# A graph network layer on one core: 17 of 49 edge chunks' node rows fetched ahead, at the stage borders, a reordered destination pass, and written-out loops

## The chip, the cores and the metric

The kernel runs on one core of a Trainium2 chip. The metric is the device time of one execution in microseconds, the median over several runs. A core has five engines, each with its own instruction stream: PE (TensorE, matrix products), DVE (VectorE), ACT (ScalarE), POOL (GpSimd) and SP (SyncE). Here POOL issues all indirect DMAs (gathers and scatters by a list of row numbers) and SP all plain ones. The engines wait for each other only by semaphores.

## The reference

A graph has N = 50,000 nodes with rows x of D = 128 floats, and E = 25,000 edges from `src` to `dst` (sorted by `dst`), each with 128 floats. Two layers are computed, each followed by a layernorm over the 128 values of a row:

```python
def _sage_conv(x, src, dst, Wl, bl, Wr):            # three times, relu between
    msg = x[src]
    summed = segment_sum(msg, dst, num_segments=N_NODES)
    cnt = segment_sum(ones(E), dst, num_segments=N_NODES)
    mean = summed / maximum(cnt, 1.0)[:, None]
    return mean @ Wl.T + bl + x @ Wr.T

def _L1_gnn_ref(x, edges, ...):                     # 8 heads of 16
    q = (x @ Wq)[src]; k = (x @ Wk)[dst]; v_nodes = x @ Wv
    attn = einsum('ehd,ehd->eh', q, (k + edges @ Wek) * scale) @ W_exp
    attn = segment softmax of attn over src
    agg = segment_sum(attn * (v_nodes[dst] + edges @ Wev), src)
    return (v_nodes - agg) @ W_out

x = layernorm(x + three _sage_conv(x))
x = layernorm(x + _L1_gnn_ref(x, edge_attr))
```

Only nodes that are a destination have a mean other than zero; only nodes that are a source have an `agg` other than zero.

## The kernel before

Edges are worked on in NC = 49 chunks of CH = 512, nodes in NN = 98 chunks of 512; a chunk has TPC = 4 tiles of 128 rows. One indirect DMA moves one tile, so a chunk takes four. The stages follow each other in time:

- *sort* (0 to 160 us): DVE makes the row lists.
- *mean0, mean1, mean2* (160 to 1069.6): per edge chunk, POOL gathers rows into the ring GX of U = 8 chunks (L698). PE turns them (L908), in mean1 and mean2 applies a layer (L912), and ACT writes `hsrc` with its relu (L1087). DVE adds up rows of one destination with a scan (L1410: `flag` is zero where a new destination begins, and each scan starts from the last column of the one before). PE makes the product (L919), DVE divides by the counts (`mean_scale`, L1417), and SP stores the chunk in the table mean_product0, 1 or 2 (`prod_store`, L575). mean1 gathers from table 0 and mean2 from table 1, so each begins on POOL when the last store of the one before has landed. Beside this, mean1 and mean2 compute 49 *dense* node chunks each, as if no node had a mean: load (L557), three layers (L795, L874, L878, L894), sum (L1364), norm, store into x_prime (`x_store`, L564).
- *dst* (1069.6 to 1518.4): the nodes that are destinations are computed again, with their means: x rows into GX, turn (`chain_t`, L795), layers 1 to 3 (`chain_1`, `chain_2`, `chain_y`) with the three products loaded by SP (`pl_load`, L609, into PL, whose rows the profile calls hsrc), sum (L1359, L1362), norm (L1388), and an indirect *put* into x_prime by POOL (L765). Beside it the row list for attend is made: SP loads a chunk of numbers (`low_load`, L552), DVE a one-hot (`look_hot`, L1455), PE the look-up (`look_up`, L948), DVE the result (`look_take`, L1464 and L1471).
- *attend* (1518.4 to 2259.9): three gathers per edge chunk, attention, its rows into the table `attended`; beside it the 98 node chunks without attention.
- *rest* (2259.9 to 2538.1): attended rows are loaded by SP into XN (`rest_load`) and put into the output by POOL (L765).

The x rows at `dst` need no earlier result. So 25 of the 49 chunks, the even ones, are *parked*: POOL gathers them ahead of dst into `park`, a ring of PARKS = 4 chunks (L720, `parking(i)` is chunk 2i), SP stores them in the table x_at_dst (`park_store`, L583), and in dst SP loads them back into GX (`parked_load`, L622). Before mean1's first gather three stand, after chunk 7 three, then one after each of 13, 19, ... 43; mean2 has the same; the last stands behind mean2. The 24 odd chunks are gathered by POOL in dst (L750).

The order of work is written out by hand. `run` takes stages with a lead: at step s it emits, in the order of the list, each stage for chunk s + lead. It repeats eight steps in a loop on the engine (`Fori`), with what doesn't fill eight written out ahead and behind; the waits in the loop are against registers. `unrolled` does the same without a loop, and POOL uses it throughout. A ring slot is taken again when its last user has signalled, so a wait reads "after chunk c - 8".

## Time and profile before

| | us |
|---|---|
| median of 3 runs (lowest, highest) | 2539.97 (2539.64, 2544.5) |
| profiled execution | 2539.86 |
| its span, first to last instruction | 2538.1 |
| stages by POOL: mean0, mean1, mean2 | 260.8, 332.8, 315.9 |
| dst, attend, rest | 448.8, 741.5, 278.2 |
| busy: PE, DVE, ACT, POOL | 1743.3, 1716.6, 1139.1, 1755.0 |

POOL's busy time in the six stages is 197.5, 258.4, 245.3, 296.1, 562.2 and 193.1 us. A row of a time view is one instruction or a run of like ones: start, duration, engine, line, operation, output<-inputs, and in brackets how long the engine had been idle and what it waited for ("issue" is nothing that the profile shows). Groups give count, busy time, mean duration and the idle time ahead of them by what ended it.

### The profile page before, as it was taken

The numbers are of one execution on the slowest core, as the hardware profiler recorded it, in microseconds if no ns is written. First come the engines' busy times: TensorE is split into PE (matmuls) and PEld (weight loads), VectorE is DVE, ScalarE is ACT, GpSimd is POOL, SyncE is SP. The second block draws the span as 40 slices with busy tenths as digits, with TensorE's granted clock in tenths as the row PEclk, the third lists the DMA queues.
The fourth block names the chain that finished last, engine by engine and source line by source line (L and its number), as shares of the span: only waits on it lengthen the run. The fifth ranks groups of instructions, "written<-read, shape, count | busy, mean of one in ns | idle before, by whom it ended". The sixth has DMA issues, their size and how long they took to land.

```text
span 2538.1 us, 40507 instructions
## 1 busy us (share of the span) xinstructions
PE 1743.3 (69%) x9906; PEld 1246.3 (49%) x9906; DVE 1716.6 (68%) x5656; ACT 1139.1 (45%) x2655; POOL 1755.0 (69%) x1778
## 2 busy tenths in 40 slices
PE   4655666998878988867778756888878877860000
PEld 2325665666645665546656545555555555540000
DVE  7777887787757777756676644989888878870000
ACT  7961111555535555313333325767666666640000
POOL 0037777777777777717777777777777777766776
PEclk7558999999989999878899877999999999985555
DMA  0016766776767576565666624454555545433221
GB/s 23 1 49 151 168 163 164 211 213 178 220 179 206 169 225 194 158 159 147 168 175 167 190 85 135 154 156 152 148 150 156 143 145 152 141 95 114 90 90 51
DMA packets 374366, 370.40 MB, mean 146 GB/s; under 512 B 47379, under 2 KB 289950, under 8 KB 374210
## 3 DMA queue, kind: packets, MB, share of 16 engines
q1 hardware_dynamic: 317762, 259.71, 34.8%
q0 software_dynamic: 56448, 109.10, 16.8%
q14 instruction: 118, 0.97, 0.1%
q8 instruction: 38, 0.62, 0.1%
HBM read 239.45 MB, written 135.79 MB: 148 GB/s over the span
## 4 chain that ended last, share of the span: by engine, by line
POOL 38%; issue 19%; DVE 19%; PE 12%; DMA 5%; ACT 5%; DVEq 1%; SPq 0%; POOLq 0%; ACTq 0%
POOL GX L698 20%; POOL hsrc L698 6%; POOL out_dram L765 6%; POOL park L720 3%; PE bank L948 2%; DMA GX<-in_x_dram,col_i 2%; DVE stats L1372 2%; ACT normed L1042 2%; ACT normed L1043 2%; PE bank L874 2%; POOL x_prime L765 2%; PE bank L795 2%; PE bank L878 1%; DVE hsrc L1523 1%; PE bank L919 1%
## 5 line engine op out<-in xcount | busy, mean ns | idle before, releaser
L698 POOL DMA_INDIRECT GX<-mean_product,lookup x392 | 414.8, 1058 | 119.5 <-issue 118.6
L698 POOL DMA_INDIRECT GX<-in_x_dram,col_i x196 | 186.2, 950 | 210.6 <-issue 209.4
L874 PE MATMUL bank<-h,wt 128*128 128x512 f32 x588 | 308.9, 636 | 1.0 <-ACT h L1056 0.7
L1072 ACT ACTIVATE logv<-mv,eps 128x4 f32<-128x4 f32 x245 | 72.2, 295 | 486.5 <-DVE mv L1377 486.4
L765 POOL DMA_INDIRECT x_prime<-normed,col_i x196 | 197.0, 1005 | 118.9 <-DVE normed L1388 65.9
L765 POOL DMA_INDIRECT out_dram<-XN,col_i x196 | 193.1, 985 | 75.8 <-issue 49.0
L698 POOL DMA_INDIRECT GX<-in_edge_attr_dram,col_i x196 | 187.6, 957 | 61.7 <-issue 59.3
L698 POOL DMA_INDIRECT hsrc<-x_prime,lookup x196 | 188.9, 964 | 59.7 <-issue 59.7
L698 POOL DMA_INDIRECT hsrc<-x_prime,col_i x196 | 185.6, 947 | 59.7 <-issue 59.7
L1410 DVE TENSOR_TENSOR_SCAN seg<-flag,seg,hsrc 128x512 f32<-128x512 bf16 x98 | 126.4, 1290 | 120.2 <-ACT hsrc L1087 116.5
L894 PEld LDWEIGHTS bank<-wt,h 128*128 128x128 f32 x1176 | 151.8, 193 | 49.9 <-issue 48.0
L1167 ACT ACTIVATE normed<-bank,shift,rstd 128x128 f32<-128x128 f32 x392 | 147.7, 457 | 44.9 <-DVE shift L1568 44.9
L919 PE MATMUL bank<-wt,seg 128*128 128x128 f32 x1176 | 162.8, 283 | 7.0 <-DVE prod L1417 3.7
L795 PE MATMUL bank<-ident,hsrc 128*128 128x128 f32 x468 | 86.2, 316 | 113.4 <-DMA hsrc<-x_prime,lookup 47.5
L908 PE MATMUL bank<-ident,GX 128*128 128x128 f32 x588 | 96.2, 289 | 97.6 <-DMA GX<-mean_product,lookup 66.4
L1388 DVE TENSOR_SCALAR normed<-res,mv,rstd 128x128 f32<-128x128 f32 x588 | 161.2, 354 | 0.0
L795 PE MATMUL bank<-ident,XN 128*128 128x128 f32 x784 | 131.6, 295 | 39.3 <-DMA XN<-x_prime 23.8
L894 PE MATMUL bank<-wt,h 128*128 128x128 f32 x1176 | 156.1, 276 | 1.4 <-ACT h L1061 1.4
L919 PEld LDWEIGHTS bank<-wt,seg 128*128 128x128 f32 x1176 | 148.5, 198 | 13.8 <-DVE seg L1410 12.2
L795 PEld LDWEIGHTS bank<-ident,XN 128*128 128x128 f32 x784 | 102.5, 153 | 97.0 <-issue 92.0
L1023 PE MATMUL bank<-wt,hsrc 128*128 128x128 f32 x784 | 120.3, 303 | 33.7 <-ACT normed L1167 33.5
L1023 PEld LDWEIGHTS bank<-wt,hsrc 128*128 128x128 f32 x784 | 108.9, 214 | 70.2 <-issue 70.2
(219 smaller groups left out, 4621.9 us busy)
## 6 DMA issues: line engine op xcount, KB each, us to landing
mean_product<-prod SPq DMA_DIRECT2D x147, 256.0 KB
hsrc<-mean_product SPq DMA_DIRECT2D x147, 256.0 KB, 4.9
XN<-in_x_dram SPq DMA_DIRECT2D x98, 256.0 KB
x_prime<-normed SPq DMA_DIRECT2D x98, 256.0 KB, 3.3
XN<-x_prime SPq DMA_DIRECT2D x98, 256.0 KB
out_dram<-normed SPq DMA_DIRECT2D x98, 256.0 KB, 2.5
flag<-same_dst_row SPq DMA_DIRECT2D x147, 128.0 KB, 4.5
XN<-low_row SPq DMA_DIRECT2D x98, 128.0 KB
```

Source lines behind the costliest of these rows:

```text
L698: pool.indirect_dma_start(buf[:, c.slot(U), t, :], None, table, bass.IndirectOffsetOnAxis(ap=cols[:, at:at + 1], axis=0)).then_inc(sig.of( ...
L720: pool.indirect_dma_start(park[:, one.slot(PARKS), t, :], None, x, bass.IndirectOffsetOnAxis(ap=rows[:, at:at + 1], axis=0)).then_inc(park ...
L765: pool.indirect_dma_start(table, bass.IndirectOffsetOnAxis(ap=cols[:, at:at + 1], axis=0), rows[:, t, :], None, bounds_check=N - 1, oob_is ...
L795: return pe.transpose(dst, src, ident[0:src.shape[0], 0:src.shape[0]])
L874: last = pe.matmul(psum[:, :], wt[:, T_R[i], :], before[:, c.slot(2), :], start=True, stop=not dst_phase)
L894: last = pe.matmul(y[:, t * P:(t + 1) * P], h2[:, c.slot(2), t * P:(t + 1) * P], wt[:, T_R[2], :], start=False, stop=t == TPC - 1, skip_gr ...
L908: last = pe.matmul(psum[:, t * P:(t + 1) * P], GX[:, c.slot(U), t, 0:D], ident[:, :], is_transpose=True, start=t == 0, stop=c.phase == "me ...
L919: last = pe.matmul(bank[3 + c.slot(2)][:, t * P:(t + 1) * P], seg[:, c.slot(2), t * P:(t + 1) * P], wt[:, T_L[int(c.phase[-1])], :], start ...
L1023: last = pe.matmul(bank[6][:, t * P:(t + 1) * P], node_t[:, node.slot(4), t * P:(t + 1) * P], wt[:, T_OUT, :], start=True, stop=True)
L1167: last = act.activation(normed[:, node.slot(4), t, :], norm_rows(node)[:, t, :], ACT.Identity, bias=shift[:, s, t:t + 1], scale=rstd[:, s, ...
L1388: last = dve.tensor_scalar(normed[:, c.slot(4), t, :], norm_rows(c)[:, t, :], mv[:, s, t, 0:1], rstd[:, s, t:t + 1], ALU.subtract, ALU.mult)
L1410: dve.tensor_tensor_scan(seg[:, c.slot(2), :], flag[:, c.slot(4), :], rows, seg[:, before.slot(2), CH - 1:CH], ALU.mult, ALU.add).then_inc ...
```

## The change

1. `run` is gone; SP, PE, ACT and DVE use `unrolled` in each stage, with constants in the waits.
2. 17 chunks are parked, the even ones from 0 to 32. In mean1 three stand at the border and one each after chunks 20 and 36; in mean2 six at the border and one each after 20 and 36; four stand behind mean2, ahead of the dst gathers. The other 32 chunks are gathered in dst. Park stores get a signal of their own, `park_out`, and stand first in a step of SP's list; those within a stage are issued nine steps after the gather.
3. In dst chunk c stands in GX's slot c + 1 (`in_ring`).
4. The product loads of dst's first five chunks and the loads of the first parked ones stand in SP's list of mean2, from step 40 on. In dst the leads of the look-up become 4 (load), 3 (one-hot), 2 (PE) and 1 (take), and on PE it stands behind the layers; before, they were 11, 10, 9 and 9, and it stood ahead of them.
5. Eight attended chunks are loaded at step 43 of attend, all at once; before, four, one each at steps 45 to 48.
6. All small loads share one semaphore, as do the key stores and loads of the sort.

```diff
-def run(eng, phase, stages, count, to_end=True, middle=None):
...
+def unrolled(phase, stages, count, middle=None):
...
-EARLY = 4
+EARLY = 8
...
-        NPARK = -(-NC // 2)
+        NPARK = 17
+        PARKED = [2 * i for i in range(NPARK)]
...
-            first = {"mean1": 0, "mean2": 12}[phase]
-            after = {-1: 3, U - 1: 3} | {k: 1 for k in range(13, NC, 6)}
...
+            order, at = {}, {"mean1": 0, "mean2": 5, "dst": 13}[phase]
+            for k, n in {"mean1": ((-1, 3), (20, 1), (36, 1)), "mean2": ((-1, 6), (20, 1), (36, 1)), "dst": ((-1, 4),)}[phase]:
+                order[k] = [parking(i) for i in range(at, at + n)]
+                at += n
...
             def park_store(one):
                 sp.wait_ge(park_in.of(one), park_in.after(one))
                 hold(sp, "sp")
-                sp.dma_start(parked[one.index()], ...).then_inc(park_out.of(one), 48)
+                sp.wait_ge(park_out.of(one), park_out.free(one))
+                sp.dma_start(parked[one.index()], ...).then_inc(park_out.of(one), 16)
...
-                        when.setdefault(1 + i if k < 0 else k + i, []).append(one)
+                        when.setdefault(i if k < 0 else k + 9 if phase != "dst" else i, []).append(one)
...
-            park_store(parking(NPARK - 1))
-            added.end(sp, "dense")
-            m_stored.end(sp, "mean2")
...
+                if c.index() < U:
+                    read = At("mean2", 0, 3 * c.index() + 3)
+                    sp.wait_ge(m_seg.of(read), m_seg.after(read))
+                    sp.wait_ge(m_stored.of(c), m_stored.after(At("mean2", 0, c.index())))
...
-            unrolled("dst", [(11, low_load), (6, parked_load), (4, pl_load)], NC)
+            unrolled("mean2", [(DENSE + 8, parks_stored("mean2")), (6, flag_load), (DENSE + 8, second(x_load)), (1, prod_store), (DENSE, second(x_store)),
+                               (0, early(pl_load, 40, 5)), (0, early(parked_load, 41, U))], NC)
+            added.end(sp, "dense")
+            unrolled("dst", [(6, later(parked_load, U)), (5, later(pl_load, 5)), (5, parks_stored("dst")), (4, low_load)], NC)
...
-                if isinstance(c.j, int) and c.index() >= NC - EARLY:
...
+                if c.index() == NC - 6:
                     f_turned.end(sp, "attend")
+                    for i in range(EARLY):
+                        rest_load(At("rest", 0, i))
...
-            park_gather(parking(NPARK - 1))
+            for one in parks_behind("dst")[-1]:
+                park_gather(one)
...
-            m_scaled.end(pe, "mean2")
-
-            run(pe, "dst", [(9, look_up), (4, chain_t), (3, chain_1), (2, chain_2), (1, chain_y)], NC)
+
+            unrolled("dst", [(4, chain_t), (3, chain_1), (2, chain_2), (1, chain_y), (2, look_up)], NC)
...
-            run(dve, "dst", [(10, look_hot_rows), (9, look_take), (1, add_gathered), (0, norm)], NC)
+            unrolled("dst", [(1, look_take), (1, add_gathered), (3, look_hot_rows), (0, norm)], NC)
```

On POOL, the end of mean2 and the start of dst stand before like this: the last gathers of mean2 (GX<-mean_product1), parks, direct gathers of dst (GX<-in_x_dram) and puts (x_prime<-normed).

```order
L698 DMA GX<-mean_product1,lookup 128x128 x24
L720 DMA park<-in_x_dram,col_i 128x128 x4
L698 DMA GX<-mean_product1,lookup 128x128 x20
L720 DMA park<-in_x_dram,col_i 128x128 x4
L750 DMA GX<-in_x_dram,col_i 128x128 x12
L765 DMA x_prime<-normed,col_i 50000x128 x4
L750 DMA GX<-in_x_dram,col_i 128x128 x4
```

And now, from mean2's border on:

```order
L731 DMA park<-in_x_dram,col_i 128x128 x24
L709 DMA GX<-mean_product1,lookup 128x128 x84
L731 DMA park<-in_x_dram,col_i 128x128 x4
L709 DMA GX<-mean_product1,lookup 128x128 x64
L731 DMA park<-in_x_dram,col_i 128x128 x4
L709 DMA GX<-mean_product1,lookup 128x128 x48
L731 DMA park<-in_x_dram,col_i 128x128 x16
L763 DMA GX<-in_x_dram,col_i 128x128 x12
L778 DMA x_prime<-normed,col_i 50000x128 x4
L763 DMA GX<-in_x_dram,col_i 128x128 x4
```

Six parks now stand at mean2's border, two within the stage, and four instead of one between mean2's last gather and the first gathers of dst.

On PE, the start of dst before: the last product of mean2 (bank<-wt,seg), look-ups (bank<-dst_table,XN), the first turn (bank0<-ident,GX) and the first layer (L874); four more pairs of look-ups stand where lines are left out.

```order
L919 MATMUL bank4<-wt,seg 128x128 x4
L919 MATMUL bank3<-wt,seg 128x128 x4
L948 MATMUL bank3<-dst_table,XN 128x256 x4
L948 MATMUL bank4<-dst_table,XN 128x256 x4
...
L948 MATMUL bank3<-dst_table,XN 128x256 x4
L948 MATMUL bank4<-dst_table,XN 128x256 x4
L795 MATMUL bank0<-ident,GX 128x128 x4
L948 MATMUL bank3<-dst_table,XN 128x256 x4
L948 MATMUL bank4<-dst_table,XN 128x256 x4
L795 MATMUL bank0<-ident,GX 128x128 x4
L874 MATMUL bank1<-h0,wt 128x512
```

And now:

```order
L935 MATMUL bank4<-wt,seg 128x128 x4
L935 MATMUL bank3<-wt,seg 128x128 x4
L808 MATMUL bank0<-ident,GX 128x128 x8
L890 MATMUL bank1<-h0,wt 128x512
L894 MATMUL bank1<-ident,hsrc 128x128 x4
L808 MATMUL bank0<-ident,GX 128x128 x4
L890 MATMUL bank1<-h0,wt 128x512
L894 MATMUL bank1<-ident,hsrc 128x128 x4
L890 MATMUL bank2<-h1,wt 128x512
L894 MATMUL bank2<-ident,hsrc 128x128 x4
L966 MATMUL bank3<-dst_table,XN 128x256 x4
L966 MATMUL bank4<-dst_table,XN 128x256 x4
```

The turns of chunks 0 and 1 (the row x8) now follow mean2's last product at once, and the first look-up stands behind the second layer of chunk 0.

On SP, the start of dst before: product stores, the last park store, and the loads of numbers for the look-up (XN<-low_row), parked rows (GX<-x_at_dst) and products (hsrc<-mean_product).

```order
L575 DMA mean_product<-prod 128x4x128 [waits m_scaled0] x4
L583 DMA x_at_dst<-park 128x512 [waits ea_got_or_park_in0]
L552 DMA XN<-low_row 128x512 [waits m_stored3,m_stored2,look_hot0,m_stored1,added0,m_stored0]
L552 DMA XN<-low_row 128x512 [waits look_hot0] x5
L622 DMA GX<-x_at_dst 128x512 [waits m_turned0,pl_in_or_park_out0]
L552 DMA XN<-low_row 128x512 [waits look_hot0] x2
L622 DMA GX<-x_at_dst 128x512 [waits m_turned0,pl_in_or_park_out1]
L609 DMA hsrc<-mean_product 128x4x128 [waits u2_done0,added0]
```

And now:

```order
L608 DMA hsrc<-mean_product 128x4x128 [waits m_seg0,m_stored0]
L608 DMA hsrc<-mean_product 128x4x128 x2
L569 DMA mean_product<-prod 128x4x128 [waits m_scaled0]
L621 DMA GX<-x_at_dst 128x512 [waits m_turned0,park_out0]
L569 DMA mean_product<-prod 128x4x128 [waits m_scaled0] x2
L621 DMA GX<-x_at_dst 128x512 [waits m_turned0,park_out1]
L578 DMA x_at_dst<-park 128x512 [waits added0,ea_got_or_park_in5,park_out1]
L578 DMA x_at_dst<-park 128x512 [waits ea_got_or_park_in6,park_out0]
L546 DMA XN<-low_row 128x512 [waits look_hot0]
```

Product and parked loads now stand between mean2's product stores, and the loads for the look-up behind them, in turn with the park stores.

## Rows read from the trace of the kernel before

**Rows 1.** POOL's groups in mean1 (420.9 to 753.7): line, names, count, busy, mean ns, idle

```profile
L698 POOL DMA_INDIRECT GX<-mean_product,lookup x196 | 207.9, 1061 | 59.7 <-issue 59.1 <-DVE lookup L1471 0.3 <-PE bank L912 0.3
L720 POOL DMA_INDIRECT park<-in_x_dram,col_i x48 | 50.5, 1053 | 14.6 <-issue 14.6
```

**Rows 2.** POOL's groups in mean2 (753.7 to 1069.6)

```profile
L698 POOL DMA_INDIRECT GX<-mean_product,lookup x196 | 206.9, 1056 | 59.7 <-issue 59.4 <-PE bank L912 0.3
L720 POOL DMA_INDIRECT park<-in_x_dram,col_i x36 | 38.3, 1065 | 11.0 <-issue 11.0
```

**Rows 3.** POOL's groups in dst from the first put on (1137.7 to 1516.5)

```profile
L765 POOL DMA_INDIRECT x_prime<-normed,col_i x196 | 197.0, 1005 | 118.9 <-DVE normed L1388 65.9 <-issue 50.3 <-DMA x_prime<-normed,col_i 2.7
L750 POOL DMA_INDIRECT GX<-in_x_dram,col_i x84 | 83.4, 993 | 27.0 <-issue 24.2 <-DMA x_prime<-normed,col_i 1.3 <-DVE normed L1388 0.9
```

**Rows 4.** POOL's groups in attend (1518.4 to 2259.9), the one of three with a wait

```profile
L698 POOL DMA_INDIRECT GX<-in_edge_attr_dram,col_i x196 | 187.6, 957 | 61.7 <-issue 59.3 <-PE bank L795 2.4
```

**Rows 5.** POOL's group in rest (2259.9 to 2538.1)

```profile
L765 POOL DMA_INDIRECT out_dram<-XN,col_i x196 | 193.1, 985 | 75.8 <-issue 49.0 <-DMA XN<-attended 17.0 <-DMA out_dram<-XN,col_i 9.7
```

**Rows 6.** POOL in order of time, mean2 to dst: start, duration, idle before

```profile
1068.50 0.94 POOL L698 DMA_INDIRECT GX<-mean_product,lookup  x1 [0.30 <-issue]
1069.75 1.24 POOL L720 DMA_INDIRECT park<-in_x_dram,col_i  x1 [0.30 <-issue]
...
1137.71 1.02 POOL L765 DMA_INDIRECT x_prime<-normed,col_i  x1 [47.72 <-DVE normed L1388]
```

**Rows 7.** POOL in order of time, in rest

```profile
2269.49 0.98 POOL L765 DMA_INDIRECT out_dram<-XN,col_i  x1 [4.07 <-DMA XN<-attended]
...
2281.03 0.98 POOL L765 DMA_INDIRECT out_dram<-XN,col_i  x1 [6.67 <-DMA XN<-attended]
```

**Rows 8.** PE in order of time, mean2 to dst

```profile
1071.89 1.11 PE L908 MATMUL bank<-ident,GX 128*128 128x128 f32 x4 [1.68 <-DMA GX<-mean_product,lookup]
...
1077.48 1.55 PE L919 MATMUL bank<-wt,seg 128*128 128x128 f32 x8 [1.87 <-DVE prod L1417]
1086.61 1.87 PE L948 MATMUL bank<-dst_table,XN 128*128 128x256 bf16 x8 [7.58 <-DVE XN L1455]
1090.68 1.87 PE L948 MATMUL bank<-dst_table,XN 128*128 128x256 bf16 x8 [2.20 <-DVE lookup L1471]
...
1112.67 1.06 PE L795 MATMUL bank<-ident,GX 128*128 128x128 f32 x4
```

**Rows 9.** The chain that ended last, 1076 to 1092: start, duration, what

```profile
1079.85 2.78 DMA mean_product<-prod
```

**Rows 10.** The scan's instructions in mean1, 455 to 468, ahead of the loop

```profile
L1410 DVE TENSOR_TENSOR_SCAN seg<-flag,seg,hsrc x3: 1283/1284/1284, 456.6 to 466.6; 128x512 f32<-128x512 bf16 x3
```

**Rows 11.** The same line in the loop, 472 to 596, and what it waited for

```profile
L1410 DVE TENSOR_TENSOR_SCAN seg<-flag,seg,hsrc x22: 1283/1284/1337, 472.6 to 595.5; 128x512 f32<-128x512 bf16 x22
...
  ACT hsrc L1087: 20.8, 22
```

**Rows 12.** DVE in order of time, a step of mean1's loop

```profile
532.57 0.67 DVE L1417 TENSOR_TENSOR prod<-bank,col_f 128x512 f32<-128x512 f32 x1
```

**Rows 13.** PE in order of time: mean1's first and last turn, mean2's first

```profile
452.61 0.60 PE L908 MATMUL bank<-ident,GX 128*128 128x128 f32 x4
...
740.43 0.66 PE L908 MATMUL bank<-ident,GX 128*128 128x128 f32 x4 [0.57 <-DMA GX<-mean_product,lookup]
...
768.96 0.49 PE L908 MATMUL bank<-ident,GX 128*128 128x128 f32 x3
```

**Rows 14.** POOL in order of time, a park of mean2

```profile
921.84 1.66 POOL L720 DMA_INDIRECT park<-in_x_dram,col_i  x1 [0.30 <-issue]
```

**Rows 15.** DVE in order of time, the scan at that park

```profile
921.47 1.28 DVE L1410 TENSOR_TENSOR_SCAN seg<-flag,seg,hsrc 128x512 f32<-128x512 bf16 x1 [0.81 <-ACT hsrc L1087]
```

**Rows 16.** DVE in order of time, the loop's return in attend, one of four

```profile
1691.40 0.15 DVE L1500 COPY hsrc<-hsrc 128x1 f32<-128x1 f32 x1 [3.28 <-issue]
```

**Rows 17.** Stretches: length, PE, PEld, DVE, ACT, POOL busy, clock, DMA share, GB/s

```profile
753.70:1069.60 315.90, 272.25 (x1440) 189.50 (x1440) 228.30 (x730) 160.38 (x341) 245.26 (x232) 0.93 0.65 192
1137.70:1516.30 378.60, 284.14 (x1741) 220.58 (x1739) 251.93 (x1048) 125.63 (x273) 280.36 (x280) 0.88 0.59 155
```

## What the change was predicted to do

> **What bounds the kernel now.** I read the table by stage first: POOL, which issues every indirect DMA, carries 193 to 562 us of work in each stage, but so do PE and DVE, and shares of busy time don't decide it. The groups of POOL by line do: in mean1 and mean2 its idle time is almost all "issue", 0.30 us behind each instruction [rows 1, 2], in attend too [rows 4]. So an indirect DMA with its gap costs (207.9 + 59.7) / 196 = 1.365 us in mean1 and 1.360 in mean2, a park 1.356 and 1.369, and these stages last as long as POOL's list. Only in dst and rest does POOL wait for data: 65.9 us for `normed`, 17.0 for XN<-attended [rows 3, 5]. In order of time most of the first is one wait of 47.72 us ahead of the first put [rows 6], and the second is three waits such as those in [rows 7]. The time can fall by taking such waits away, not by taking work from PE or DVE, and not by dropping parks: what is no longer parked is gathered directly, at about the same price, and POOL issues 1764 indirect DMAs before and after.
>
> **The change, part by part.** Let T be the end of POOL's last gather of mean2, 1069.44 now (1068.50 + 0.94).
>
> *Parks moved: mean1.* Twelve chunks (48 instructions) were parked in mean1; now three stand at its border and two within (20 instructions). POOL would be through with mean1 at 420.9 + 196 x 1.365 + 8 x 1.356 = 699. Then come the six chunks at mean2's border. The first four use free buffers: 16 x 1.356 = 21.7, to 721. The fifth and sixth (parks 9, 10) wait until the parks of two of those four buffers (5, 6) are stored, and these stores stand on SP behind mean1's last product store. So the end of mean1's PE chain now counts. Its first turn is at 452.6 and its last at 740.4 [rows 13]; the loop's step, scan to scan on DVE, is (595.5 - 472.6) / 21 = 5.85 us [rows 11]. In code without a loop the three scans ahead of it are (466.6 - 456.6) / 2 = 5.00 apart [rows 10], but there the scaling of 0.67 isn't yet done between them [rows 12]; with 0.6 of it on the path I take 5.6 for a written-out step, between 5.0 and 5.85. The last turn is then at 452.6 + 48 x 5.6 = 721.4. From the last turn of mean2 to the end of its last store is 1071.89 to 1082.63, 10.7 us [rows 8, 9], so mean1's last store lands at 732 and the park store behind it about then. Eight more instructions make 743 for mean2's first gather, against 753.7: minus 10.5, with a new wait of some 11 us on POOL in it. PE isn't later: its turns are 28.5 apart over the border now [rows 13], 721.4 + 28.5 = 750, while the first gather lands at 751.
>
> *Mean2.* 196 x 1.360 + 8 x 1.369 = 277.5 (36 parks before [rows 2], 8 within the stage now). T = 743.3 + 277.5 = 1021, 48.5 us earlier. The PE chain with 48 steps of 5.6 from 751 is at 1020: it just keeps up, and at 5.85 it doesn't (a rival below).
>
> *The early destination pass.* Four parked chunks and the gathers of chunks 1, 3 and 5 follow on POOL: 28 instructions. The 16 of the same kind that stand there now took from 1069.75 to 1089.99, 20.2 us, or 1.265 each (the end is 1137.71 - 47.72 [rows 6]). So POOL asks for the first put at T + 0.3 + 28 x 1.265 = T + 35.7. What it waits for: today PE's chain starts late, since six look-up rounds of 1.87 + 2.20 = 4.07 us stand ahead of the turns, and these wait for loads that queue behind the last product store [rows 8, 9]. After the change turns stand first, but PE takes its instructions in order, and its second turn reads chunk 1, the fifth chunk on POOL's list after T: 20 x 1.265 + 0.3 = T + 25.6. A gather reaches PE 2.45 us after its instruction's end (1069.44 to 1071.89 [rows 6, 8]), so that turn runs at T + 28. Now it runs at 1112.67 and the first put follows 25.0 later [rows 6, 8]; the same three layers, two chunks' sums and norm stand between, with two look-ups in place of three. First put: T + 53. The wait shrinks from 47.7 to about 17; it does not vanish, because four parks (20 us) are now ahead of what PE needs. The early product loads (15 of 256 KB in mean2's tail, where the DMA share is 0.65 [rows 17]) are hidden by POOL's lead; I book 2 us, of 0 to 6.
>
> *The rest of dst.* After the first put stood 196 puts and 84 gathers, 378.6 us [rows 17], 1.352 each with all waits, or (197.0 + 83.4) / 280 + 0.30 = 1.301 without [rows 3]. Now it is 196 + 116 = 312: 406 to 422, I take 414, since from chunk 33 on eight instructions stand to a chunk and give the chain more time. With 2.3 to attend as now: from T, 53 + 414 + 2.3 = 469 against 448.8 before. So moving parks here costs 20 of the 48 us; work in dst is only moved, its waits are 31 us shorter.
>
> *Attend.* 588 instructions, no wait but 2.4 us [rows 4]: 741.5 as before. Written-out loops take away four stalls of about 3 us at the loop's returns on DVE [rows 16], yet POOL doesn't wait there, so by rows they are worth nothing. The Trainium skill ("Runtime: NRT & Kernel Launch", Instruction fetch mechanics) says a taken branch to code outside the fetched window stalls the engine, and that this is a reason to unroll. The row agrees with it (3.28 us [rows 16]); whoever booked it in full would take off 4 x 3 = 12 us more and forecast 2485.
>
> *Rest.* The three waits for attended rows go, as the eight chunks are loaded five steps before attend ends: minus 17.0 [rows 5]. The ninth load waits for the first put alone, and seven more chunks of puts, 28 x 1.235 = 35 us ((193.1 + 49.0) / 196 each [rows 5]), cover it. Merged semaphores and six more credits at SP's start: plus 0.3.
>
> Sum: first put 1021 + 53 = 1074; attend begins at 1074 + 414 + 2.3 = 1490 (1518.4 before), rest at 2232, the span ends at 2232 + 278.2 - 17.0 + 2.3 = 2495. The profiled execution had 2539.86 us for a span of 2538.1, at the median of the runs (2539.97), so 1.8 is added: **2497 us**, 43 less. By stage: mean1 minus 10.4, mean2 minus 38.4 (315.9 to 277.5), dst plus 20, rest minus 17, and 2.3 for the small ones.
>
> **Rivals.**
> 1. *The step does not shorten.* The scan still waits for ACT [rows 11], and if that part is the same without the loop, 5.85 stays: mean1's last turn is at 733.4, mean2's first gather at 755, T at 1033: 12 later, 2509. For it: the straight stretch is only three scans long.
> 2. *POOL is held by the scan in mean2.* A park issued 0.37 us after a scan began took 1.66 instead of 0.94 [rows 14, 15]. With step and gathers now nearly in rhythm (5.6 and 5.44) this may strike each chunk: 5.44 + 0.28 = 5.72, 14 us over mean2 and 1 at the border: 2512. Against it: the means of [rows 1, 2] already hold such cases. The Trainium skill ("SBUF — State Buffer", Who interferes with whom) has this rule: a VectorE instruction with two SBUF inputs shares a port with GpSimd's reads, and the later one is blocked entirely. The 1.66 agrees.
> 3. *One wait stays.* The early loads or the last attended rows are not there in time, and 17 come back at rest or at the first put: 2514.
> 4. *The first put is ready when POOL asks*, since the chain behind chunk 1 is shorter than now: 17 less, 2480.
> 5. *Slower: the look-up enters the chain.* Now look-ups run nine chunks ahead and cost PE no wait; afterwards two ahead, each between VectorE's one-hot and its take. PE's busy step in dst is 284.1 / 49 = 5.8 [rows 17]; if a whole round of 4.07 [rows 8] joins it in series, 9.9. POOL has 6 instructions to a chunk until 33, 6 x 1.327 = 7.96: 1.94 x 34 = 66 more, 2563. It costs something from 7.96 on and makes the kernel slower from 7.96 + 43 / 34 = 9.2. Against it: VectorE has 251.9 / 49 = 5.1 busy us a step [rows 17] and makes the one-hot a step ahead.
>
> **How the numbers follow.** Forecast (2486 to 2506) 0.55; rivals 1 to 5: 0.14, 0.12, 0.08, 0.06, 0.05. The range from 2476 to 2518 takes in 1 to 4, with the bounds of dst (8 either way) and of the early loads; it leaves out the slower case and misses not thought of. About 0.2% (5 us) is what can be told from no change: faster 0.94, same 0.01, slower 0.05.
>
> **What would show it.** Scans 5.6 apart in mean1; a POOL wait of about 11 us ahead of park 9, between mean1 and mean2; T near 1021; ahead of the first put a POOL wait of 17 us and, on PE, a second turn released by a gather; attend's length unchanged; no wait over 1 us on XN<-attended. The prediction is wrong if scans stay at 5.85, if the first put waits 30 us or more, or if dst takes over 8.3 us a chunk up to chunk 33.

## The result, and the profile after

The changed kernel takes 2502.28 us (median; 2498.87 to 2507.6) against 2539.8 for the kernel before: a ratio of 0.985 with a 95% interval of 0.983 to 0.987. The profiled execution took 2499.88 us with a span of 2498.1. The forecast was 2497.

| | before | forecast | after |
|---|---|---|---|
| mean0's first gather | 160.1 | 160.5 | 164.1 |
| mean1's last turn on PE | 740.4 | 721.4 | 722.0 |
| mean2's first gather | 753.8 | 743 | 742.2 |
| T, end of mean2's last gather | 1069.4 | 1021 | 1022.3 |
| first put | 1137.7 | T + 53 | 1075.9 = T + 53.6 |
| attend begins | 1518.6 | 1490 | 1495.7 |
| rest begins | 2260.0 | 2232 | 2236.6 |
| end of the span | 2538.1 | 2495 | 2498.1 |

POOL in order of time after the change, at the places where it waits or passes into another stage (start, duration, idle before):

```profile
164.13 1.14 POOL L709 DMA_INDIRECT GX<-in_x_dram,col_i  x1 [154.84 <-issue]
...
703.82 1.54 POOL L709 DMA_INDIRECT GX<-mean_product,lookup  x1 [0.30 <-issue]
705.66 0.94 POOL L731 DMA_INDIRECT park<-in_x_dram,col_i  x1 [0.30 <-issue]
...
732.24 0.94 POOL L731 DMA_INDIRECT park<-in_x_dram,col_i  x1 [5.84 <-DMA x_at_dst<-park]
...
742.21 0.94 POOL L709 DMA_INDIRECT GX<-mean_product,lookup  x1 [0.30 <-issue]
...
1021.33 0.95 POOL L709 DMA_INDIRECT GX<-mean_product,lookup  x1 [0.30 <-issue]
...
1075.85 1.02 POOL L778 DMA_INDIRECT x_prime<-normed,col_i  x1 [18.59 <-DVE normed L1405]
...
1495.67 0.99 POOL L709 DMA_INDIRECT GX<-in_edge_attr_dram,col_i  x1 [2.27 <-issue]
...
2236.57 1.02 POOL L778 DMA_INDIRECT out_dram<-XN,col_i  x1 [0.30 <-issue]
```

Against [rows 6]: the wait of 47.72 us has become 18.59, and a new one of 5.84 stands ahead of the fifth park at mean2's border. Against [rows 7]: no wait on XN<-attended is left; rest takes 261.5 us, 16.6 less than before. Its group, and those of dst from the first put on (they answer to [rows 5, 3]):

```profile
L778 POOL DMA_INDIRECT x_prime<-normed,col_i x196 | 197.2, 1006 | 87.1 <-issue 52.7 <-DVE normed L1405 33.2 <-DMA x_prime<-normed,col_i 1.2
L763 POOL DMA_INDIRECT GX<-in_x_dram,col_i x116 | 112.8, 973 | 39.0 <-issue 33.1 <-DMA x_prime<-normed,col_i 3.3 <-DVE res L1379 1.3
...
L778 POOL DMA_INDIRECT out_dram<-XN,col_i x196 | 192.7, 983 | 59.7 <-issue 48.4 <-DMA out_dram<-XN,col_i 11.3
```

POOL does the same work as before (1750.9 us busy, 1755.0 before), so some 36 of the 40 us are time in which it no longer waits. PE in order of time shows what releases the first put, to be read beside [rows 8]:

```profile
23.52 1.73 PE L808 MATMUL bank<-ident,wraw 128*128 128x128 f32 x7 [23.52 <-DMA b<-in_L_gnn_bl_dram]
...
459.45 0.60 PE L924 MATMUL bank<-ident,GX 128*128 128x128 f32 x4
...
722.04 0.60 PE L924 MATMUL bank<-ident,GX 128*128 128x128 f32 x4
...
1033.02 0.60 PE L808 MATMUL bank<-ident,GX 128*128 128x128 f32 x4
1050.24 1.11 PE L808 MATMUL bank<-ident,GX 128*128 128x128 f32 x4 [16.62 <-DMA GX<-in_x_dram,col_i]
```

PE is through with mean2 and turns chunk 0 at 1033.0. Then it waits 16.6 us for chunk 1, which POOL gathers behind four parks. The chain that ended last runs the same way (start, duration, what):

```profile
1045.09 0.95 POOL GX L763
1046.34 3.86 DMA GX<-in_x_dram,col_i
1050.24 1.11 PE bank L808 x4
...
1069.89 0.91 PE bank L910 x8
1070.83 0.70 DVE res L1376
...
1073.91 1.03 DVE normed L1405 x4
```

The step of the mean passes, from the scan's instructions in mean1 (answers to [rows 11]):

```profile
L1427 DVE TENSOR_TENSOR_SCAN seg<-flag,seg,hsrc x36: 1283/1284/1285, 501.4 to 697.7; 128x512 f32<-128x512 bf16 x36
```

That is (697.7 - 501.4) / 35 = 5.61 us a step, 5.85 before. One term was missed: PE's first instruction starts at 23.5 us instead of 16.8, and mean0's first gather comes 4.0 us later.

### The profile page after: what moved, and what is told of

Read it like the earlier page. It is cut to its first block, busy times and chain, and to the rows that moved or that the text cites. A ratio compares the mean times of both kernels' runs of the same rounds, so it can differ in the third digit from the quotient of the medians.

```text
span 2498.1 us, 37189 instructions
## 1 busy us (share of the span) xinstructions
PE 1743.7 (70%) x9906; PEld 1240.7 (50%) x9906; DVE 1714.7 (69%) x5656; ACT 1137.7 (46%) x2655; POOL 1750.9 (70%) x1778
## 4 chain that ended last, share of the span: by engine, by line
POOL 29%; DVE 24%; issue 20%; PE 10%; ACT 9%; DMA 7%; SPq 1%; DVEq 0%; POOLq 0%; ACTq 0%
POOL GX L709 14%; POOL out_dram L778 6%; POOL hsrc L709 5%; DVE stats L1389 4%; DMA GX<-in_x_dram,col_i 3%; ACT normed L1059 3%; ACT normed L1060 3%; PE bank L890 2%; DVE mv L1394 2%; PE bank L808 2%; POOL x_prime L778 2%; DVE prod L1434 2%; PE bank L894 2%; DVE hsrc L1540 1%; POOL GX L763 1%
## 5 line engine op out<-in xcount | busy, mean ns | idle before, releaser
L709 POOL DMA_INDIRECT GX<-mean_product,lookup x392 | 418.7, 1068 | 119.8 <-issue 117.6
L709 POOL DMA_INDIRECT GX<-in_x_dram,col_i x196 | 186.4, 951 | 214.3 <-issue 211.8
L778 POOL DMA_INDIRECT x_prime<-normed,col_i x196 | 197.2, 1006 | 87.1 <-issue 52.7
L763 POOL DMA_INDIRECT GX<-in_x_dram,col_i x128 | 124.2, 970 | 42.6 <-issue 36.8
L894 PEld LDWEIGHTS bank<-ident,hsrc 128*128 128x128 f32 x784 | 118.4, 216 | 59.2 <-issue 59.2
```

The lines of the kernel that those rows point to most:

```text
L709: pool.indirect_dma_start(buf[:, c.slot(U), t, :], None, table, bass.IndirectOffsetOnAxis(ap=cols[:, at:at + 1], axis=0)).then_inc(sig.of( ...
L763: pool.indirect_dma_start(GX[:, ring.slot(U), t, :], None, x, bass.IndirectOffsetOnAxis(ap=col_i[:, V_DST_A, at:at + 1], axis=0))\
L778: pool.indirect_dma_start(table, bass.IndirectOffsetOnAxis(ap=cols[:, at:at + 1], axis=0), rows[:, t, :], None, bounds_check=N - 1, oob_is ...
L894: last = pe.matmul(psum[:, t * P:(t + 1) * P], PL[:, c.slot(U), i, t, :], ident[:, :], start=False, stop=t == TPC - 1)
```

## The experiments

Each is the changed kernel with one edit unless it says otherwise. Ratios are to the kernel before, run beside it. T is the end of mean2's last gather in that profile.

| run | median us | ratio, interval | mean1's last turn | mean2's first gather | T | first put |
|---|---|---|---|---|---|---|
| changed kernel again | 2503.98 | 0.986 (0.985 to 0.988) | 725.1 | 745.4 | 1023.3 | T + 53.4 |
| gathers first | 2489.72 | 0.979 (0.978 to 0.981) | 724.7 | 744.6 | 1024.6 | T + 38.4 |
| gathers first, products late | 2493.35 | 0.979 (0.977 to 0.981) | 723.7 | 743.6 | 1024.7 | T + 42.5 |
| products late | 2503.98 | 0.985 (0.983 to 0.986) | 722.6 | 743.2 | 1023.1 | T + 55.8 |
| look-ups first | 2518.79 | 0.991 (0.990 to 0.993) | 721.6 | 742.0 | 1020.9 | T + 73.4 |
| loops in mean1, mean2 | 2518.72 | 0.992 (0.990 to 0.993) | 733.8 | 753.5 | 1037.4 | T + 54.0 |
| rest as before | 2522.9 | 0.994 (0.993 to 0.996) | 722.2 | 742.7 | 1024.4 | T + 54.0 |
| parks inside mean2 | 2506.82 | 0.986 (0.985 to 0.988) | 724.7 | 734.0 | 1027.2 | T + 54.3 |
| small loads apart | 2501.78 | 0.984 (0.983 to 0.986) | 719.1 | 739.4 | 1017.6 | T + 54.3 |
| gathers first, small loads apart | 2483.37 | 0.977 (0.976 to 0.978) | 718.7 | 739.1 | 1018.3 | T + 39.6 |
| the same with five park buffers | 2480.44 | 0.975 (0.973 to 0.977) | 723.9 | 739.5 | 1021.1 | T + 37.6 |
| kernel before, loops written out | 2535.88 | 0.997 (0.996 to 0.998) | 740.0 | 753.3 | 1070.1 | T + 66.5 |

**The changed kernel again**, as the base.

> The changed kernel again, beside the others of this group, as the base that they are compared with. Expected as measured: about 2500 us, 39 less than the kernel before; POOL waits of 5.8 us ahead of the fifth park at mean2's border and of 18.6 us ahead of the first put of dst.

Measured 2503.98 us, with waits of 5.90 and 17.07 us.

**Gathers first.** On POOL the direct gathers of chunks 1, 3 and 5 ahead of the parks, and on SP the stores of these parks five steps later:

```diff
-            for one in parks_behind("dst")[-1]:
-                park_gather(one)
+            def dst_parks(c):
+                if c.index() == 0:
+                    for one in parks_behind("dst")[-1]:
+                        park_gather(one)
...
-            unrolled("dst", [(7, dst_gather), (1, put), (0, settle)], NC)
+            unrolled("dst", [(7, dst_gather), (1, dst_parks), (1, put), (0, settle)], NC)
...
-... (5, later(pl_load, 5)), (5, parks_stored("dst")), (4, low_load)], NC)
+... (5, later(pl_load, 5)), (4, low_load), (0, parks_stored("dst"))], NC)
```

> The changed kernel with one move: the four parks ahead of dst stand on POOL behind the direct gathers of chunks 1, 3 and 5 instead of ahead of them, and their stores on SP five steps later. My theory: the 18.6 us that POOL waits for the first put come from PE's second turn, which waits for chunk 1, the fifth chunk on POOL's list. With chunk 1 first on the list that turn follows mean2's last product; the first put is ready some 37 us after mean2's last gather, POOL asks for it at 35.7, and 16 to 17 us go: about 2483. Rival: the chain of layers, product loads and sums is what is late, whatever stands first on POOL; then the wait stays at 10 us or more and the time at 2492 or above.

Measured 2489.72 us, 14.3 less than the base, where 16 to 17 were expected. PE and POOL in order of time:

```profile
1037.01 1.09 PE L810 MATMUL bank<-ident,GX 128*128 128x128 f32 x4 [0.78 <-ACT h L1070]
```
```profile
1060.50 0.95 POOL L731 DMA_INDIRECT park<-in_x_dram,col_i  x1 [0.30 <-issue]
1062.97 1.02 POOL L780 DMA_INDIRECT x_prime<-normed,col_i  x1 [1.53 <-DVE normed L1407]
```

The second turn comes at T + 12.4 instead of T + 28 and is released by ACT, not by a gather; POOL's wait is 1.53 us. So the place of four parks in the list was all but 1.5 us of the remaining wait, and the rival (a chain that is late anyway) falls.

**Products late**, in the changed kernel and with gathers first:

```diff
-... (0, early(pl_load, 40, 5)), (0, early(parked_load, 41, U))], NC)
+... (0, early(parked_load, 41, U))], NC)
...
-... (5, later(pl_load, 5)), ...
+... (5, pl_load), ...
```

> The changed kernel without the early product loads: the loads of dst's first five chunks stand on SP in dst again, each ahead of a park store, behind mean2's last product store. My theory: PE's second turn in dst waits for its gather until 28 us after mean2's last gather, and the first product loads land before that, so nothing is lost; and the turns of mean2's last three chunks come sooner, as the transfers no longer meet: 0 to 2 us either way, the wait ahead of the first put stays at 17 to 19. Rival: the products are what the first layers wait for: 5 us more or above.

> The changed kernel with the direct gathers of chunks 1, 3 and 5 ahead of the four parks, and without the early product loads. My theory: with the gather's wait gone the products are what chunk 0's first layer waits for: their loads are issued behind mean2's last product store, some 15 us after mean2's last gather, and land 5 us later, 20 us after it, where that layer now runs at 13 to 14: the first put comes 5 to 8 us later than in the run with gathers first alone, T + 44 to 46, and the time is 2494 to 2497. Rival: loads this late are hidden here too, since PE still ends mean2's products: 0 to 2 us, 2490.

Alone it measured 2503.98, the median of the base. Its profile still shows a loss: the first put comes at T + 55.8 in place of 53.4, with a POOL wait of 20.51 us and not the 17 to 19 expected. Chunk 1's last gather lands 5.83 us after its start, 2.74 in the base, while SP now issues the product loads. So behind four parks the early loads are worth about 2 us at the first put, which the median doesn't show. With gathers first PE does wait for them:

```profile
1043.41 2.08 PE L896 MATMUL bank<-ident,hsrc 128*128 128x128 f32 x8 [7.05 <-DMA hsrc<-mean_product]
```

and the first put comes at T + 42.5 in place of 38.4, 4 us and not the 5 to 8 expected. The medians, 2493.35 and 2489.72, have intervals that cover each other; the trace shows the wait, the times do not show its price.

**Look-ups first:**

```diff
-unrolled("dst", [(4, chain_t), (3, chain_1), (2, chain_2), (1, chain_y), (2, look_up)], NC)
+unrolled("dst", [(9, look_up), (4, chain_t), (3, chain_1), (2, chain_2), (1, chain_y)], NC)
...
-unrolled("dst", [(1, look_take), (1, add_gathered), (3, look_hot_rows), (0, norm)], NC)
+unrolled("dst", [(10, look_hot_rows), (9, look_take), (1, add_gathered), (0, norm)], NC)
...
-... (5, parks_stored("dst")), (4, low_load)], NC)
+unrolled("dst", [(11, low_load), ..., (5, parks_stored("dst"))], NC)
```

> The changed kernel with the look-ups of dst in their old place: ahead of the layers on PE, with leads of 11 (load), 10 (one-hot), 9 (PE) and 9 (take). My theory: six rounds of 4.07 us stand ahead of PE's first turn again, which then runs near 1060, the second a round later, 12 us behind the 1050 of the changed kernel; the first put and all behind it are 11 to 12 us later, and the wait ahead of it 30: 2514. Rival: the rounds fit into the 16.6 us that PE waits for chunk 1's gather: 0 to 4 us more. A second rival, against my forecast of dst: look-ups two chunks ahead cost PE time at each step, and then the stretch behind the first put is shorter here than the 417 us of the changed kernel, by 5 us or more.

Measured 2518.79, 14.8 more than the base. The first put is at T + 73.4, later by 20 and not by 12:

```profile
1045.49 1.87 PE L966 MATMUL bank<-dst_table,XN 128*128 128x256 bf16 x8 [11.73 <-DVE XN L1472]
```
```profile
1094.25 1.02 POOL L778 DMA_INDIRECT x_prime<-normed,col_i  x1 [37.75 <-DVE normed L1405]
```

PE's first turn comes at 1067.4 in place of the 1060 expected, because the loads for the look-up now stand on SP behind the early product and parked loads (issued from 1039.2 on). From the first put to the last the stretch is 416.8 us, and 417.2 in the base: look-ups two chunks ahead cost nothing there, so rival 5 of the prediction, the slower case, falls by its price.

**Loops back in mean1 and mean2** on PE, ACT and DVE:

```diff
-                    unrolled(f"mean{i}", [(1, mean_prod), ...
+                    run(pe, f"mean{i}", [(1, mean_prod), ...
...
-                    unrolled(f"mean{i}", [(3, mean_keep), ...
+                    run(act, f"mean{i}", [(3, mean_keep), ...
...
-                    unrolled(f"mean{i}", [(3, mean_seg), ...
+                    run(dve, f"mean{i}", [(3, mean_seg), ...
```

> The changed kernel with PE, ACT and DVE looping over eight steps again in mean1 and mean2, as before the change; all else, SP's list too, stays written out. My theory: the scan's step goes from 5.59 back to 5.85, mean1's last turn from 722 to about 734, and since the fifth park at mean2's border waits for a store behind mean1's last product, mean2's first gather and all behind it come 11 to 12 us later: 2511. Rival: POOL's list bounds mean1 and mean2 and its lead takes up the longer step: 0 to 2 us.

Measured 2518.72, 14.7 more.

```profile
L1451 DVE TENSOR_TENSOR_SCAN seg<-flag,seg,hsrc x35: 1282/1284/1344, 498.7 to 698.0; 128x512 f32<-128x512 bf16 x35
```
```profile
743.56 0.94 POOL L755 DMA_INDIRECT park<-in_x_dram,col_i  x1 [13.35 <-DMA x_at_dst<-park]
```

The step is (698.0 - 498.7) / 34 = 5.86 again, and POOL's wait at mean2's border 13.35 instead of 5.90. With it mean2's first gather comes 8.2 us later. T is 14.1 later: mean2 itself takes 6.0 us more, as POOL's 196 gathers there take 213.7 us in place of 207.2 in the base:

```profile
L733 POOL DMA_INDIRECT GX<-mean_product,lookup x196 | 213.7, 1090 | 59.7 <-issue 59.1 <-PE bank L952 0.6
```

The dearer ones are those that meet a scan. Each of the gathers of mean2 that take over 1.1 us begins while a scan of DVE runs; above the 0.94 or 0.95 of the others they cost 28.5 us here and 21.4 in the base. Why the loops make them dearer is open.

**The kernel before with its loops written out:** in `run`

```diff
-    with eng.Fori(0, whole) as j:
-        for u in range(U):
-            for lead, f, _ in stages:
-                f(At(phase, j, u + lead))
-    for s in range(whole * U, count):
+    for s in range(0, count):
         single(s)
```

> The kernel before, with its loops written out on SP, PE, ACT and DVE, and nothing else changed. My theory: the scan's step in mean1 falls from 5.85 to 5.6 and DVE's stalls of 3 us at the loops' returns in attend go, but POOL's list, with the parks inside the stages, bounds mean1, mean2 and attend, so neither reaches the end: within 3 us of the kernel before, 2538 to 2543. Rival 1: the stalls count, and 12 us or more go. Rival 2: the shorter step lets mean1 end sooner, and 5 to 12 us go.

Measured 2535.88 beside 2541.97 for the kernel before: 6 us less, where at most 3 were expected, and the interval (0.996 to 0.998) excludes both no change and the 12 of rival 1. The size is rival 2's, but not its way: mean1's last turn (740.0) and mean2's first gather (753.3) stand where they stood. The profiled run of it (2539.22 us, its slowest of ten) has the old waits of 46.14, 4.16, 6.62 and 6.45 us, so where the 6 us go is open. So writing out is worth some 6 us in the kernel before, where POOL's list bounds the mean passes, and 15 in the changed kernel: 8 at mean2's border, where POOL now waits for PE's chain, and 6 in mean2's gathers.

**Rest as before:**

```diff
-EARLY = 8
+EARLY = 4
...
-                if c.index() == NC - 6:
+                if c.index() >= NC - EARLY:
                     f_turned.end(sp, "attend")
-                    for i in range(EARLY):
-                        rest_load(At("rest", 0, i))
+                    rest_load(At("rest", 0, c.index() - (NC - EARLY)))
```

> The changed kernel with the loads of attended rows as before the change: four, one each at steps 45 to 48 of attend, in place of eight at step 43. My theory: the three waits of POOL for XN<-attended, 4.1, 6.7 and 6.3 us, come back in rest, and 16 to 17 us with them: 2516. Rival: the stores of attend ahead of them on SP were late only by the loops, and written out the four loads are there in time: 0 to 5 us.

Measured 2522.9, 19 more; POOL's waits are back:

```profile
2246.22 0.98 POOL L777 DMA_INDIRECT out_dram<-XN,col_i  x1 [4.95 <-DMA XN<-attended]
...
2259.00 0.98 POOL L777 DMA_INDIRECT out_dram<-XN,col_i  x1 [7.93 <-DMA XN<-attended]
...
2269.45 0.98 POOL L777 DMA_INDIRECT out_dram<-XN,col_i  x1 [5.61 <-DMA XN<-attended]
```

Their gaps above the usual 0.30 make 17.6 us; the rest lies within the scatter of the runs (2517.18 to 2528.51).

**Parks inside mean2:**

```diff
-"mean2": ((-1, 6), (20, 1), (36, 1))
+"mean2": ((-1, 3), (8, 1), (16, 1), (24, 1), (32, 1), (38, 1))
```

> The changed kernel with three of the six parks at mean2's border moved into mean2: three at the border and one each after chunks 8, 16, 24, 32 and 38. My theory: the three parks at the border fill time in which POOL must wait for mean1's last store in any case. With three alone POOL comes to mean2's first gather at 721 and waits until the store has landed, near 732: 10 to 12 us in place of 5.8, and the three moved ones then lengthen mean2's list by 3 x 5.5 = 16 us: mean2's last gather 5 to 7 us later, the time 2508 to 2510 beside 2503. Rival: the park stores ahead of them delay the border as much as the parks fill it (the sixth park ends 10 us after the store has landed), and the time is the same or shorter.

POOL waits at the border as expected, now for the product store itself:

```profile
733.98 0.94 POOL L709 DMA_INDIRECT GX<-mean_product,lookup  x1 [10.20 <-DMA mean_product<-prod]
```

T is 3.9 us later than in the base and the time 2506.82 beside 2503.98. The direction is the one expected; the size, 3 in place of 5 to 7 us, is not resolved (both ratios are 0.986).

**Small loads apart**, alone and with gathers first:

```diff
-... .then_inc(w_loaded, 16)          (W_exp and the three biases)
+... .then_inc(small_loaded, 16)
...
-            pe.wait_ge(w_loaded, LOADED)
+            pe.wait_ge(w_loaded, 16 * len(W_FILES))
```

> The changed kernel with the small loads (W_exp and the three biases) on a semaphore of their own again, so that PE's first turn waits only for the twelve weights. The trace of the changed kernel shows that turn at 23.5 us in place of 16.8, and DVE's sort waiting 22.7 us for PE in place of 19.1. My theory: PE's marks matrix products and the sort's turns stand in one queue, so the late start reaches each of the 14 waits of the sort, and 3.6 us come back: mean0's first gather at 160.5 in place of 164.1, the time 2499 to 2501 beside 2503. Rival: the sort's longer waits have another cause, and the first gather stays at 164.

> Both mends at once: direct gathers of chunks 1, 3 and 5 ahead of the four parks, and the small loads apart. My theory: the two act in different stages and both on POOL's list, so they add: 14 and 3.6 us less than the changed kernel, about 2486, the shortest of all. Rival: the earlier start is given back at the border of mean0 and mean1, where POOL would wait for mean0's last store: 2490, as with the first mend alone.

What DVE waited for in the sort, in the changed kernel:

```profile
DVE hsrc L1271 <- PE bank L808: 22.7, 14, 2.3
```

and with the small loads apart, with PE and POOL in order of time:

```profile
DVE hsrc L1272 <- PE bank L809: 19.4, 14, 2.2
```
```profile
17.50 1.73 PE L809 MATMUL bank<-ident,wraw 128*128 128x128 f32 x7 [17.50 <-DMA wraw<-in_L_gnn_Wev_dram]
```
```profile
161.23 1.14 POOL L710 DMA_INDIRECT GX<-in_x_dram,col_i  x1 [151.94 <-issue]
```

3.3 us of DVE's waits and 2.9 us of the start come back. Alone the time falls by 2.2, within the scatter; with gathers first it is 2483.37, 6.4 less than gathers first alone and 20.6 less than the base, and that interval stands clear of the base's.

**Five park buffers**, on top of these two: `PARKS = 5`.

> Both mends (gathers first, small loads apart) and a ring of five park buffers in place of four. My theory: at mean2's border the fifth park then finds a free buffer, only the sixth waits for a store behind mean1's last product, and POOL comes to it 5 us later: its wait there falls from 6.0 to about 1 us and the time from 2483 to 2478 or 2479. Rival: mean2's first gather waits for mean1's last store anyway and that lands no sooner than 735; then it moves by 1 to 2 us at most.

Measured 2480.44, 3 less, with intervals that cover each other (0.973 to 0.977, 0.976 to 0.978). POOL's wait, now ahead of the sixth park, is 4.92 us, not 1:

```profile
728.62 0.94 POOL L732 DMA_INDIRECT park<-in_x_dram,col_i  x1 [0.30 <-issue]
734.49 0.94 POOL L732 DMA_INDIRECT park<-in_x_dram,col_i  x1 [4.92 <-DMA x_at_dst<-park]
```

But in this profile mean1's chain ended 5.2 us later than in the one with four buffers (723.9, 718.7). Counted from that last turn, mean2's first gather follows after 15.6 us; in the ten profiles with four buffers and six parks at the border it follows after 19.8 to 20.6 (in the base 725.1 to 745.4). Up to there the fifth buffer saves its park's 5 us. At T less of it is left: T follows the last turn by 297.2 us, and by 298.2 to 302.2 in the nine of these ten without loops.

## Why the prediction came out as it did

**What bounds the kernel.** As put: POOL's list. What a run adds to it or takes from it comes back in the time: 14.3 us for a wait of 15.5 (gathers first), 14.7 for 7.5 us of wait and 6.0 more in mean2 (loops), 19 for 17.6 (rest). Look-ups first gave 14.8 for 20.7; in its profile mean2 ended 2.4 us sooner than in the base and attend was 2.2 shorter.

**mean1.** Its last turn at 722.0 (forecast 721.4) is right by two errors that cancel. I took the first turn where it was, 452.6; it came at 459.45. PE's last work of mean0 began 4.1 us late, as everything behind the sort was, and from there to the turn PE took 21.8 us in place of 19.1; why, is open. And I used 5.6 for all 48 steps; that is the step of the bulk (5.61), but the last ones, without dense chunks beside them, are shorter (the last four, from scan to scan, 5.07, 5.08, 2.80 and 2.39): (722.04 - 459.45) / 48 = 5.47. The new wait at the fifth park was put at 11 us and was 5.84, not because the store landed sooner but because POOL came later: it began mean1 at 425.2 instead of 420.9 and ended it at 705.4 instead of 699.

**Mean2 and the early destination pass.** T (1022.3), the second turn on PE (T + 28.0), the first put (T + 53.6) and POOL's wait (18.6; 17 forecast) came as worked out. That four parks ahead of chunk 1's gather are what is late was the step that decided the forecast, and gathers first shows it. The 2 us booked for the early product loads were not seen: T is 1023.1 without them, 1022.3 and 1023.3 with them. Written-out loops give T nothing by themselves (1070.1 for 1069.4). With the parks moved and the loops of mean1 and mean2 kept it is 1037.4, and with both 1023.3. No run moves the parks and nothing else; that POOL's shorter list is what ends the two stages sooner is read from the rows.

**Dst, attend, rest.** From the first put to the last 417.6 us went (414 forecast, 406 to 422 as bounds), attend took 740.9 (741.5), rest 261.5 (261.2). By the group lines of dst, without the wait ahead of the first put, POOL's idle time above 0.30 us an instruction is 87.1 + 39.0 - 18.6 - 312 x 0.30 = 13.9 us. Before it was 14.2 by [rows 3], and 414 had left room for 8.

One of the signs named for a wrong prediction did come: from the first put of chunk 0 to that of chunk 33 a chunk took (1359.19 - 1075.85) / 33 = 8.59 us, more than 8.3. The look-ups are not its cause, since with look-ups first it is 8.57. The step that failed here is the count of six instructions a chunk up to chunk 33. On POOL the gathers stand seven chunks ahead of the puts, so there are eight to a chunk from the put of chunk 26 on. Up to it a chunk took 8.12 us, as before the change (8.10), and from there to the put of chunk 41 10.34. The first put of chunk 33, in order of time on POOL:

```profile
1359.19 1.02 POOL L778 DMA_INDIRECT x_prime<-normed,col_i  x1 [0.30 <-issue]
```

The four stalls at the loop's returns in attend, 12.1 us on DVE before, are gone, and attend is as long as it was, in the kernel before with its loops written out too (742.5). So the 12 us that whoever booked the Trainium skill's rule on branches ("Runtime: NRT & Kernel Launch", Instruction fetch mechanics) in full would have taken off did not come; POOL hid those stalls, as the rows said.

**The other step that failed** is "Merged semaphores and six more credits at SP's start: plus 0.3". The credits (first counts that SP gives to signals as it starts) are about that: DVE's first instruction on the keys moved from 11.82 to 12.21. But the merged semaphore made PE wait for eleven more loads before its first instruction, 6.7 us. I looked at the start of the kernel as if PE's work there were cover. The 14 turns of the sort stand in PE's queue behind the work that started late, and DVE waits for each: 19.1 us became 22.7, POOL began 4.0 us later, and small loads apart brought 2.9 of it back. It doesn't show in the total, because it reaches the end only by mean1's first turn, where the two errors cancel. Of the profiled run's 2.9 us over the forecast, 1.9 stand ahead of the first put and 3.6 in dst (417.6 for 414); attend and rest, with the 2.3 us booked for small terms, are 2.6 under. The median is 2.4 above that run.

**Rivals.** The step did shorten, so rival 1 fell. With loops put back mean1's last turn is at 733.8 and mean2's first gather at 753.5, as it said (733.4, 755); the time rose by 14.7 where I had 12, with 6.0 of it in mean2, which the rival did not have. Rival 2, POOL held by the scan, is real, but most of its price was paid before: a gather of mean1 that begins 0.50 us after a scan began takes 1.53 us and ends 0.75 us after it:

```profile
692.63 1.53 POOL L709 DMA_INDIRECT GX<-mean_product,lookup  x1 [0.32 <-issue]
```
```profile
692.13 1.28 DVE L1427 TENSOR_TENSOR_SCAN seg<-flag,seg,hsrc 128x512 f32<-128x512 bf16 x1 [0.70 <-ACT hsrc L1104]
```

In mean2 40 of the 196 gathers now take over 1.1 us. All 40 begin while a scan runs, and together they cost 23.7 us above the others; before there were 27, and they cost 21.2. So the mean rose only from 1056 to 1068 ns, 2.4 us in all and not 14 (1057 in the base, and 1090 with loops, the dearest seen):

```profile
L709 POOL DMA_INDIRECT GX<-mean_product,lookup x196 | 209.3, 1068 | 59.9 <-issue 58.6 <-PE bank L928 1.2
```

The rule in the Trainium skill ("SBUF — State Buffer", Who interferes with whom), that the later of the two is blocked, agrees in kind with the 1.53 here. Rivals 3 and 4 did not happen, and rival 5 fell with look-ups first.

## What to carry to other kernels

When one engine's list bounds a kernel and its work can't shrink, ask of each item in the list who waits for it next: four transfers that nobody needed soon, placed ahead of the one that the next stage needed first, cost 15 us, and swapping them cost nothing. What a part is worth depends on what else is in the way: written-out loops gave 6 us alone and 15 beside the moved parks, and the early product loads gave about 2 us at the first put behind four parks and 4 with the gathers first, though the medians resolve neither. So parts of a change should be taken out both alone and from the mended kernel. A merged semaphore makes its waiter wait for the last of everything behind it; before calling that covered, follow the queue of the engine that now starts late.

## What the runs showed that was not expected

Runs of one kernel spread over some 9 us (the changed kernel 2498.87 to 2507.6), and the profiles show where some of it may enter. In the two profiles of the changed kernel mean1's first turn is at 459.5 and 462.5. In every profile of it and its variants with written-out mean passes mean1's last turn follows 262.5 to 263.6 us after the first, and mean2's first gather 20 us after that with four buffers and six parks at the border. Before the change POOL's list was longer than that chain; now the moment at which the chain starts goes through to mean2's first gather. Not all of it reaches the end: these two profiles are 3.2 us apart at mean2's first gather and 1.0 at T (1022.3, 1023.3), since mean2's gathers took 209.3 us in the one and 207.2 in the other. Another source is attend, where the same code took 740.9, 743.6 and 746.1 us in three profiles (the changed kernel, its second run, gathers first with small loads apart). What sets either is open.
